# Expert stage: second halves of a pair loaded as 128 rows, first halves written over them

## What was changed

The transfer of a second half now covers 128 rows, which begin 64 rows before the half, and fills all 128 partitions of the buffer; the transfer of the first half (64 rows) writes the lower 64 partitions of it, and is issued two pairs later, after a wait for the 128 rows. The table holds rows that lie 64 lower, so the region of an expert has 64 more rows ahead, and the padding write covers 128 rows of each region instead of 64. SyncE holds three groups of eight row registers instead of one. TensorE waits for one transfer of a pair instead of two, and runs 16 idle matmuls more ahead of the expert stage and 9 between its first two transpositions.

```diff
-CAP = NPAD + H
+CAP = NPAD + P
+ROWGROUPS = 3
+BEHIND = 2
...
-            sp.dma_start(xs.rearrange("(e r) d -> r e d", r=CAP)[0:H],
-                         padrow[0:H, None, :].to_broadcast([H, N_EXP, ROW]))\
+            sp.dma_start(xs.rearrange("(e r) d -> r e d", r=CAP)[0:P],
+                         padrow[:, None, :].to_broadcast([P, N_EXP, ROW]))\
               .then_inc(padw_s, 16)
...
+            row_regs = entry_registers(sp, "row", 8 * ROWGROUPS)
+            groups = [None] * ROWGROUPS
+            def load_rows(it, c):
+                g = c // 4 % ROWGROUPS
+                groups[g] = load_entries(sp, row_regs[8 * g:8 * g + 8], it * (2 * RING) + (2 * P + 2 * c), XS_ROWS - P)
...
+            def load_second(it, c):
+                wait_scattered(sp, it, c)
+                sp.dma_start(xg[:, c, :], xs[ds(row_of(c, 1), P), :]).then_inc(xb_s[c], 16)
+            def load_first(it, c):
+                if c < 0:
+                    it, c = it - 1, c + RING
+                sp.wait_ge(xb_s[c], it * 16 + 16)
+                sp.dma_start(xg[0:H, c, :], xs[ds(row_of(c, 0) + H, H), :]).then_inc(xg_s[c], 16)
             def load_turn(it, n):
+                if not isinstance(it, int) or it > 0:
+                    groups[ROWGROUPS - 1] = held_entries(sp, row_regs[8 * ROWGROUPS - 8:], XS_ROWS - P)
                 for c in range(n):
                     if c % 4 == 0 and not (isinstance(it, int) and it * RING + c == 0):
-                        rows[:] = load_entries(sp, row_regs, it * (2 * RING) + (2 * P + 2 * c), XS_ROWS - H)
-                    wait_scattered(sp, it, c)
-                    for s in range(2):
-                        sp.dma_start(xg[H * s:H * s + H, c, :], xs[ds(rows[2 * (c % 4) + s], H), :])\
-                          .then_inc(xg_s[c], 16)
+                        load_rows(it, c)
+                    load_second(it, c)
+                    if not (isinstance(it, int) and it * RING + c < BEHIND):
+                        load_first(it, c - BEHIND)
+                if isinstance(it, int) and it == TURNS:
+                    for c in range(n - BEHIND, n):
+                        load_first(it, c)
...
-            link(pool.tensor_scalar(region[:, :], iota_e[:, :], float(CAP), float(H), ALU.mult, ALU.add))
+            link(pool.tensor_scalar(region[:, :], iota_e[:, :], float(CAP), float(P), ALU.mult, ALU.add))
...
-            pool.tensor_scalar(sback[:, :], srow[:, :], -float(H), -float(H), ALU.mult, ALU.add)\
+            pool.tensor_scalar(sback[:, :], srow[:, :], -float(H), -float(P), ALU.mult, ALU.add)\
...
             b2_share(5)
+            stay_awake(*idle, 16)
...
             def transpose_pair(it, c):
-                pe.wait_ge(xg_s[c], it * 32 + 32)
+                pe.wait_ge(xg_s[c], it * 16 + 16)
...
             transpose_pair(0, 0)
+            stay_awake(*idle, 9)
             transpose_pair(0, 1)
```

More of the change, by code:

```diff
@@ L267, in gnn_moe_program @@
         padw_s = sem("padding_written")
+        xb_s = [sem(f"second_half_loaded{c}") for c in range(RING)]
         xg_s = [sem(f"tile_loaded{c}") for c in range(RING)]
@@ L400, in _, with row_of @@
             sp.wait_ge(rowtab_s, 1)
-            row_regs = entry_registers(sp, "row", 8)
-            rows = load_entries(sp, row_regs, 2 * P, XS_ROWS - H)
+            row_regs = entry_registers(sp, "row", 8 * ROWGROUPS)
[3 more added lines that the diff above has]
+                groups[g] = load_entries(sp, row_regs[8 * g:8 * g + 8], it * (2 * RING) + (2 * P + 2 * c), XS_ROWS - P)
+            def row_of(c, s):
+                return groups[c // 4 % ROWGROUPS][2 * (c % 4) + s]
+            load_rows(0, 0)
             for c in range(2):
                 sp.wait_ge(scat_s[c], 64 * (BLOCKS // 2 + (1 - c)))
+            def load_second(it, c):
[6 more added lines that the diff above has]
+                sp.dma_start(xg[0:H, c, :], xs[ds(row_of(c, 0) + H, H), :]).then_inc(xg_s[c], 16)
             def load_turn(it, n):
+                if not isinstance(it, int) or it > 0:
+                    groups[ROWGROUPS - 1] = held_entries(sp, row_regs[8 * ROWGROUPS - 8:], XS_ROWS - P)
                 for c in range(n):
                     if c % 4 == 0 and not (isinstance(it, int) and it * RING + c == 0):
-                        rows[:] = load_entries(sp, row_regs, it * (2 * RING) + (2 * P + 2 * c), XS_ROWS - H)
-                    wait_scattered(sp, it, c)
-                    for s in range(2):
-                        sp.dma_start(xg[H * s:H * s + H, c, :], xs[ds(rows[2 * (c % 4) + s], H), :])\
-                          .then_inc(xg_s[c], 16)
+                        load_rows(it, c)
[5 more added lines that the diff above has]
+                        load_first(it, c)
             expert_pairs(sp, load_turn)
```

## The computation

```python
def _L0_gnn_ref(features, adj, Wq, Wk):            # features (3327, 128), adj (3327, 3327)
    Qn, Kn = _cos_normalize(features @ Wq.T), _cos_normalize(features @ Wk.T)
    att = softmax(jnp.where(adj > 0, Kn @ Qn.T, -9e15), axis=1)
    prop_fea = att @ features                       # rows without neighbours keep features
    return 0.5 * prop_fea + 0.5 * features

def _L0_ffn_ref(x, Wr, br, W1, b1, W2, b2):        # 64 experts, 128 -> 256 -> 128, top 2
    topk_logits, topk_idx = jax.lax.top_k(xf @ Wr + br, 2)
    gates = jax.nn.softmax(topk_logits, axis=1)
    combine = zeros((T, 64)).at[arange(T)[:, None], topk_idx].add(gates)
    for e in range(64):
        h = jax.nn.relu(xf @ W1[e] + b1[e])
        out = out + combine[:, e:e + 1] * (h @ W2[e] + b2[e])
    return out

x = x + _L0_gnn_ref(_layernorm(x), adj, Wq, Wk)
x = x + _L0_ffn_ref(_layernorm(x), Wr, br, W1, b1, W2, b2)
```

## The kernel as it stood

| what | value |
| --- | --- |
| time, median of 3 runs | 513.04 us (512.24 to 514.03) |
| the profiled execution's own time | 511.31 us |
| its span | 509.5 us |
| TensorE (PE) busy | 462.3 us, 91% |
| VectorE (DVE) busy | 409.9 us, 80% |
| ScalarE (ACT) busy | 330.1 us, 65% |
| GpSimd (POOL) busy | 249.9 us, 49% |
| chain that ended last: PE, SyncE's queue, DVE | 45%, 21%, 12% |
| in it, line 412 (SyncE's issues of the loads from `xs`) | 17% |
| padding of `xs`, one transfer | 2080.0 KB, 19.6 us to landing |

### One profiled run, no edit

The page is one execution under the profiler, slowest core; times in us unless marked ns, Lnnn a source line. Parts: engine busy times, 40 slices in busy tenths (PEclk is TensorE's granted clock), DMA queues, the critical chain, the costliest instruction groups (busy, mean ns, idle before and its releaser), DMA issues.

```text
span 509.5 us, 17246 instructions
## 1 busy us (share of the span) xinstructions
PE 462.3 (91%) x5409; PEld 386.0 (76%) x5410; DVE 409.9 (80%) x1226; ACT 330.1 (65%) x784; POOL 249.9 (49%) x301
## 2 busy tenths in 40 slices
PE   6766899999999999999999999997998999999940
PEld 5543899999999999999999999975665666666620
DVE  4887669899999999999999998775677777777626
ACT  4786666766666666676666767521687788778730
POOL 6885005355282543726437264342366566666540
PEclk8899999999999999999999999999899999999975
DMA  8900786564836649345272619521222322322119
GB/s 336 244 10 0 290 316 234 225 234 162 344 126 250 211 171 326 141 183 181 118 278 69 219 54 405 190 78 42 58 76 74 75 69 76 79 74 73 39 54 349
DMA packets 30472, 83.20 MB, mean 163 GB/s; under 512 B 6415, under 2 KB 21616, under 8 KB 25700
## 3 DMA queue, kind: packets, MB, share of 16 engines
q1 hardware_dynamic: 25604, 75.63, 43.7%
q0 software_dynamic: 4320, 6.89, 4.1%
q10 hardware_dynamic: 512, 0.23, 0.2%
HBM read 72.01 MB, written 12.74 MB: 166 GB/s over the span
## 4 chain that ended last, share of the span: by engine, by line
PE 45%; SPq 21%; DVE 12%; issue 11%; POOL 5%; DMA 3%; ACT 2%; DVEq 0%; POOLq 0%; ACTq 0%
SPq L412 17%; PE score L646 16%; PE acc L664 6%; PE acc L668 6%; PE acc L666 6%; PE score L643 5%; DVE plo L1095 3%; DVE big L1042 3%; SPq L345 2%; POOL w_sb L485 2%; DMA w_sb<-yt 2%; PE score L587 1%; POOL w_sb L469 1%; DVE w_sb L1070 1%; PE route L684 1%
## 5 line engine op out<-in xcount | busy, mean ns | idle before, releaser
L646 PE MATMUL score<-big 128*128 (+1 forms) x1014 | 157.1, 273 | 0.0
L918 ACT ACTIVATE p<-score 128x512 f32<-128x512 f32 x169 | 101.1, 598 | 73.9 <-PE score L646 55.2
L1095 DVE TENSOR_TENSOR plo<-p,phi 128x512 f16<-128x512 f32 x169 | 120.1, 719 | 13.6 <-ACT phi L919 11.0
L664 PE MATMUL acc<-fx,phi 128*128 128x129 f16 x676 | 124.4, 220 | 2.0 <-DVE plo L1095 2.0
L668 PE MATMUL acc<-fx,plo 128*128 128x129 f16 x676 | 124.8, 222 | 0.0
L666 PE MATMUL acc<-fx,phi 128*128 128x128 f16 x676 | 124.2, 219 | 0.0
L568 POOL DMA_INDIRECT yt<-big x83 | 80.7, 972 | 63.1 <-issue 39.0
L919 ACT ACTIVATE phi<-score 128x512 f16<-128x512 f32 x169 | 100.7, 596 | 0.0
L643 PE MATMUL score<-idm,big 128*128 128x128 bf16 x676 | 92.7, 219 | 0.5 <-DVE big L1042 0.5
L646 PEld LDWEIGHTS score<-big 128*128 128x128 f16 x1014 | 84.8, 98 | 3.9
L534 POOL DMA_INDIRECT xs<-pay,posi x52 | 66.7, 1282 | 26.1 <-DVE posi L1187 14.0
(11 more groups left out here) (163 smaller groups left out, 873.9 us busy)
## 6 DMA issues: line engine op xcount, KB each, us to landing
big<-adj_in SPq DMA_DIRECT2D x26, 1664.0 KB, 7.4
w_sb<-w_in SPq DMA_DIRECT2D x8, 1032.0 KB, 9.6
big<-xs SPq DMA_DIRECT2D x166, 32.5 KB
big<-w_in SPq DMA_DIRECT2D x1, 3328.0 KB
xs<-padrow SPq DMA_DIRECT2D x1, 2080.0 KB, 19.6
w_sb<-yt SPq DMA_DIRECT2D x4, 512.0 KB, 5.0
big<-w_in SPq DMA_DIRECT2D x1, 1664.0 KB
big<-w_in SPq DMA_DIRECT2D x2, 768.0 KB
```

The source lines that it names most:

```text
L646: last = mm(o, qk[:, a, cols], qk[:, c, ds(b * 256, 256)], start=False, stop=(n == 2 and j == 1), skip_group_check=True)
L664: mm(acc[odd][:, i, 0:D + 1], phi[:, r, w], fx[:, t, D:FXC], start=(t == 0 and i == 0), stop=False, skip_group_check=True)
L918: A(p32[:, r, :], score[r][:, :], ACT.Exp)
L1095: V.tensor_tensor(plo[:, r, :], p32[:, r, :], phi[:, r, :], ALU.subtract).then_inc(lo_s, 1)
```

## Forecast, written ahead of the run

The prediction took SyncE's two issues a pair to pace the expert stage. Its terms, -5 for the pace, +1.5 start, +0.5 end and -1.5 clock, summed to -4.5 us, thus 508.5 us, range 503.5 to 514.

## On the chip

Change in run time: +0.45%.

| | median | ratio to the kernel before, 95% interval |
| --- | --- | --- |
| changed kernel | 514.58 us (513.79 to 517.28, 8 runs) | 1.0045 [1.0025, 1.0065] |
| kernel before, beside it | 512.64 us (510.35 to 514.03, 8 runs) | |

The change makes the kernel slower, by about 2 us. Forecast were 508.5 us and a range of 503.5 to 514. The profiled execution took 513.79 us with a span of 511.9 us.

What follows compares the result with a forecast made beforehand.

Steps and rivals of the forecast that it cites:

- the gain of 5 us: Expert stage: with SyncE quicker, pairs run at 1.50 us, TensorE's own pace, instead of 1.58; about 5 us off.
- SyncE sets the pace of the kernel before, and TensorE could run a pair in about 1.5 us: Expert stage: SyncE's two issues take 1.58 us a pair; TensorE, where loads lie ready, starts a transposition every 1.51 us.
- if that carries over, SyncE saves 0.135 us a pair: SyncE's loads: a 128-row transfer would be issued in 333 ns, as adj's is, against 468.
- 0.05 us a pair back for the wait: SyncE in the expert stage: the new wait was estimated to return 0.05 us a pair of the saving.
- the later first pair: Start of the expert stage: first half issued only when the second has landed, so first transposition about 1.5 us later.
- the clock: Start of the expert stage: idle matmuls hold full clock, first pairs take some 2 us less, of which 1.5 counted.
- The end: End of the expert stage: the chained halves cost about 0.5 us, as at the start.
- waiting for the landing does not stall the stage: Steady state: first half goes two pairs (3 us) behind; a late transfer stalls SyncE a little, the ring of 12 absorbs it.
- the padding is free: Doubled padding write: lies in a stretch where the transfer engines are idle afterwards, and costs nothing.
- The rival: SyncE's loads: 128 rows issued no faster than 64, wait adds 0.03 us a pair, later start; 516 us; chance of slower 0.17.

## Review

### Why the prediction was wrong

**The main cause.** In the kernel before, SyncE's own time per pair paces the expert stage, and the change did not shorten it: SyncE takes 18.9 us for 12 pairs instead of 18.8. Its 24 issues in that stretch take 10.7 us instead of 11.3, and everything else it executes takes 8.2 instead of 7.5. The order of the two halves (a wait, an addition to the row, two more groups of row registers) costs what loading the second half as 128 rows gives back. Shown by the kernel with the order alone and both halves of 64 rows: 12 pairs take 19.55 us (0.75 more than before, 0.65 more than the whole change) and the kernel 518.72 us, ratio 1.0117 [1.0091, 1.0144], against 515.32 us for the whole change and 512.61 us for the kernel before on that chip. So the gain of 5 us is absent, and the later arrival of each pair, below, is not paid for.

**Right: SyncE sets the pace of the kernel before, and TensorE could run a pair in about 1.5 us.** With the first halves left out, one issue of 128 rows a pair, the chain of waits runs through TensorE, the scatters follow each other in 1.50 us and the kernel took 508.14 us, ratio 0.9902 [0.9867, 0.9937].

**Wrong, the step that failed: "if that carries over, SyncE saves 0.135 us a pair".** The 333 ns at which the 128-row transfers of the adjacency matrix are issued were taken as the price of any issue of 128 rows. They are its price when wide transfers follow each other: with no narrow ones between, all 83 took 332 to 343 ns. Issued 0.2 us after a narrow transfer, the wide one took 437 ns, and the narrow one behind it 475 instead of 468; only behind a load of row numbers, once in four pairs, was the wide one down to 338. Over 12 pairs that is 0.6 us saved, 0.05 us a pair and not 0.135.

**Right in size: 0.05 us a pair back for the wait.** Measured are 0.06 (0.7 to 0.75 us over 12 pairs). Part of it is the addition of 64 to the row number, which the forecast did not count: adding it to both loads of the kernel before lengthened the register instruction from 37 to 46 ns and, with the padding, gave 514.08 us, ratio 1.0031 [1.0015, 1.0047]; with the padding alone the kernel took 512.87 us, ratio 0.9990 [0.9972, 1.0009]. In all, the term of -5 us became +0.1 us in 12 pairs, which is +0.7 us over 83 pairs.

**The start: the later first pair, right in size and on the path; the clock, right in size but off it.** The first transposition came 1.4 us later after the end of the row table (5.4 against 4.0 us; forecast 1.5). This delay belongs to SyncE's queue and stays: the issue that completes a pair starts 1.4 us later than before for the first pair (3.3 against 1.9 us after the row table) and 1.5 and 1.1 us later for the 49th in two traces of the changed kernel (80.9 and 80.5 against 79.4). The idle matmuls held the clock at 1.00 from 355 to 360; without them the changed kernel's first scatter comes 14.7 to 15.1 us after the table instead of 13.2, so they return 1.5 to 1.9 us there (forecast 1.5). But TensorE, early or late, then waits for SyncE: the idle matmuls alone in the kernel before brought the first scatter 2.2 us forward and left the time at a ratio of 1.0000 [0.9975, 1.0025]. It was a mistake to take 1.5 us off for the clock in a sum whose main term was SyncE's pace.

**The end: 0.5 us forecast, and the path is another than was thought.** The issue that completes the last pair starts 132.9 us after the row table in one trace of the changed kernel and 131.8 in the other, against 132.4 before, so SyncE has made up for most or all of its late start by then. The results gain nothing by that: from 448 us on (446 in the other trace) the chain of waits has left SyncE and runs through TensorE and GpSimd, which need 33.1 and 33.5 us for the last 22 pairs, about what the kernel with one issue a pair needs (33.0; before it was 34.2). From the last load's issue to the last scatter 10.2 and 11.2 us pass, before it was 9.9.

**Right: waiting for the landing does not stall the stage.** A first half lands 2.1 us after its issue (median), a 128-row transfer, in the kernel that has these alone, 1.8 us, and the first half of a pair is issued some 3 us after the second. SyncE paused longer than usual for it at the start (0.54 us) and at the end (0.76 us). The Trainium skill, page "DMA: Bandwidth & Descriptors", section "Anatomy of one DMA — SWDGE (gpsimd) path", gives about 2.0 us as the fixed part of a transfer on GpSimd's path; the measured 2.1 us for 32.5 KB from SyncE is close to it.

**Right: the padding is free.** With the longer regions and the doubled padding write alone the kernel took 512.87 us, ratio 0.9990 [0.9972, 1.0009].

**The rival came close, in part by luck.** It said that 128 rows are issued no faster than 64 and that the wait adds 0.03 us a pair, and named 516 us. SyncE saves 0.05 us a pair in issues and pays 0.06 in the rest, and 514.58 and 515.32 us were measured.

**Open.** The traces show 0.8 to 0.9 us more in the stage, the timed runs 2.0 and 2.7 us. The traces of the changed kernel are of its shortest executions (513.79 and 512.14 us, medians 514.58 and 515.32). Single issues that took 0.8 to 1.7 us added 3.2 us to the stage in the trace of the kernel before and 2.3 and 1.9 us in those of the changed one; without them the difference would be nearer to 2 us, an estimate, since not every long issue delays the end. The stages ahead, which the loads don't touch, end between 349.0 and 351.0 us in the eleven traces, so single traces can't place the rest. Without the idle matmuls the changed kernel had ratios of 1.0011 and 1.0028, with them 1.0045 and 1.0054; that they cost up to 1 us is possible and not settled.

### What to carry to other kernels

Where a queue of issues sets the pace, count everything that its engine executes per item: the issue, the register instruction ahead of it, the wait, the registers held across a loop. Here 9 ns at each of 166 loads went with 1 to 2 us. A delay at the start of such a queue stays on the path, while a faster start of an engine that waits for the queue does not help. Take the price of an issue from rows where it stands between the same neighbours as it will; a cheaper form that keeps the number of issues may gain far less than one issue fewer, which here gave 4.7 us (512.81 to 508.14) in a kernel that left the first halves out. The Trainium skill, page "DMA: Bandwidth & Descriptors", section "Rules for kernel authors", advises one 128-partition transfer rather than two to disjoint halves; the run with the 128-row transfer alone agrees with it, and the change kept two.

### What was not expected of the hardware

In these kernels the time of an issue goes with what was issued before it. Wide transfers among themselves took 333 ns (332 to 343), alternating with narrow ones 437 ns; narrow ones took 468 among themselves and 475 ns alternating with wide ones (medians). Behind the load of row numbers, 1.1 us after the issue before, the wide issue was short again: 0.34 us in the chain of waits of the changed kernel, with 0.47 to 0.52 for the narrow one behind it, and 0.43 to 0.44 at the next wide ones. Why, no run shows:

```profile
428.39 0.34 SPq L420
...
429.03 0.52 SPq L427
...
429.75 0.43 SPq L420
```

Now and then, mostly before 400 us, a single issue took 0.8 to 1.7 us, two to five times in a trace and often some 11 us apart (360.74, 372.38 and 383.15 in the kernel before), but never in the kernel with one wide issue a pair. What those waited for no run showed.
